# An edge-attention layer: keys first with gathers started early, values projected between the logits, operands of the sum read from the accumulator banks

## The edit

Keys alone are projected first, then the queries; the casts of the query parts go to ScalarE. x is written to memory, and its place takes 10 of the 16 buffers for key rows, so that the first 16 gathers of keys can run beside the projection of the queries. The values are projected within the stage of the logits, one tile after every eighth pair, and TensorE's loop over the pairs is unrolled: it loads each pair's tile from a table instead of running one loop for each tile. The first 16 gathers of values run in the softmax stage, where x is also read back. In the stage of the sum, VectorE reads the probabilities and the lane numbers from the accumulator banks.

```diff
...
+        x_dram = dram("x_kept", (P, T, D))
...
-                        sp.dma_start(k_dram[t * P:(t + 1) * P, :], kvs[:, t % 2, 0]).then_inc(put[t % 2], 16)
-                        sp.dma_start(v_dram[t * P:(t + 1) * P, :], kvs[:, t % 2, 1]).then_inc(put[t % 2], 16)
+                        sp.wait_ge(k_kept, t + 1)
+                        sp.dma_start(k_dram[t * P:(t + 1) * P, :], ks[:, t % 2]).then_inc(put[t % 2], 16)
                     for b in range(2):
-                        sp.wait_ge(put[b], 16 * T)
+                        sp.wait_ge(put[b], 16 * (T // 2))
+
+                @block.gpsimd
+                def _(pool):
+                    pool.wait_ge(idx_made, 1)
+                    pool.wait_ge(x_put, 16)
+                    for b in range(2):
+                        pool.wait_ge(put[b], 16 * (T // 2))
+                    for n in range(R * G):
+                        nc.gpsimd.indirect_dma_start(out=kg(n), out_offset=None, in_=k_dram,
+                                                     in_offset=bass.IndirectOffsetOnAxis(ap=idx[:, n:n + 1], axis=0)).then_inc(k_ld[n // G], 16)
...
-                    pe.wait_ge(ld, 96)
-                    for t in range(T):
-                        for i in range(3):
-                            if t >= 2:
-                                pe.wait_ge(kept, 3 * (t - 2) + i + 1)
-                            for k in range(K):
-                                last = nc.tensor.matmul(bank[0:P, 3 * (t % 2) + i, :], xT[:, k, t * P:(t + 1) * P], ws[:, i, k, :], start=(k == 0), stop=(k == K - 1))
-                            last.then_inc(made, 1)
-                        for j in batches[t]:
...
+                    pe.wait_ge(ld[0], 32)
+                    for t in range(T):
+                        if t >= 2:
+                            pe.wait_ge(k_kept, t - 1)
+                        for k in range(K):
+                            last = nc.tensor.matmul(bank[0:P, t % 2, :], xT[:, k, t * P:(t + 1) * P], ws[:, 0, k, :], start=(k == 0), stop=(k == K - 1))
+                        last.then_inc(k_made, 1)
+                        turn(t)
+                    pe.wait_ge(ld[1], 32)
+                    for t in range(T):
+                        if t >= 2:
+                            pe.wait_ge(rest[0], t - 1)
+                        for k in range(K):
+                            last = nc.tensor.matmul(bank[0:P, 2 + t % 2, :], xT[:, k, t * P:(t + 1) * P], ws[:, 1, k, :], start=(k == 0), stop=(k == K - 1))
+                        last.then_inc(q_made, 1)
+                        turn(T + t)
...
+                    for t in range(T):
+                        keep(t)
+                    for t in range(T + 2):
+                        if t < T:
+                            keep(T + t)
+                        for i in range(3):
+                            if 0 <= t - i < T:
+                                act.wait_ge(rest[i], t - i + 1)
+                                nc.scalar.copy(q3[:, i, t - i], qf[:, (t - i) % 3]).then_inc(part[i], 1)
...
+                    nc.vector.tensor_copy(bound, bounds[0:1, 1:T]).then_inc(tiled, 1)
+                    dve.wait_ge(tiled, 1)
+                    nc.vector.tensor_tensor(past, iota[0:1, 0:PAIRS].unsqueeze(1).to_broadcast([1, T - 1, PAIRS]),
+                                            bound.unsqueeze(2).to_broadcast([1, T - 1, PAIRS]), ALU.is_ge).then_inc(tiled, 1)
+                    dve.wait_ge(tiled, 2)
+                    nc.vector.tensor_reduce(qf[0:1, 1, 0:PAIRS], past.rearrange("p t n -> p n t"), X, ALU.add).then_inc(tiled, 1)
+                    dve.wait_ge(tiled, 3)
+                    nc.vector.tensor_scalar(tile_of[:], qf[0:1, 1, 0:PAIRS], float(D), None, ALU.mult).then_inc(tiled, 1)
...
+                    nc.vector.tensor_copy(idx[:], recs[:, 0:R * G, 1]).then_inc(idx_made, 1)
...
-                            dst = qf[:, 0] if i == 0 else kvs[:, t % 2, i - 1]
-                            nc.vector.tensor_tensor(dst, bank[0:P, 3 * (t % 2) + i, :], bs[:, i], ALU.add).then_inc(kept, 1)
-                        dve.wait_ge(kept, 3 * t + 1)
-                        chain(nc.vector.tensor_copy(q3[:, 0, t], qf[:, 0]))
-                        chain(nc.vector.tensor_tensor(qf[:, 1], qf[:, 0], q3[:, 0, t], ALU.subtract))
-                        chain(nc.vector.tensor_copy(q3[:, 1, t], qf[:, 1]))
-                        chain(nc.vector.tensor_tensor(qf[:, 0], qf[:, 1], q3[:, 1, t], ALU.subtract))
-                        chain(nc.vector.tensor_copy(q3[:, 2, t], qf[:, 0]))
...
+                        dve.wait_ge(k_made, t + 1)
+                        if t >= 2:
+                            dve.wait_ge(put[t % 2], 16 * (t // 2))
+                        nc.vector.tensor_tensor(ks[:, t % 2], bank[0:P, t % 2, :], bs[:, 0], ALU.add).then_inc(k_kept, 1)
+                    dve.wait_ge(ld[1], 32)
+                    for t in range(T + 2):
+                        if t < T:
+                            mark(T + t)
+                            dve.wait_ge(q_made, t + 1)
+                            if t >= 3:
+                                dve.wait_ge(part[2], t - 2)
+                            nc.vector.tensor_tensor(qf[:, t % 3], bank[0:P, 2 + t % 2, :], bs[:, 1], ALU.add).then_inc(rest[0], 1)
+                        for i in range(1, 3):
+                            if 0 <= t - i < T:
+                                dve.wait_ge(part[i - 1], t - i + 1)
+                                v = qf[:, (t - i) % 3]
+                                nc.vector.tensor_tensor(v, v, q3[:, i - 1, t - i], ALU.subtract).then_inc(rest[i], 1)
...
+            wv_ld, v_made, v_kept = sem("wv_loaded"), sem("v_made"), sem("v_kept")
+            v_put = [sem(f"v_put{b}") for b in range(2)]
+            v_pairs = [8 * t + 6 for t in range(T)]
...
+                    for t in range(T):
+                        sp.wait_ge(v_kept, t + 1)
+                        sp.dma_start(v_dram[t * P:(t + 1) * P, :], vs[:, t % 2]).then_inc(v_put[t % 2], 16)
+                    for b in range(2):
+                        sp.wait_ge(v_put[b], 16 * (T // 2))
...
+                    with pool.Fori(0, SC // (R * G) - 1) as i:
+                        for h in range(R):
+                            pool.wait_ge(idx_made[h], i + 1)
+                            pool.sem_inc(gone, 1)
+                            for g in range(G):
+                                nc.gpsimd.indirect_dma_start(out=kg(h * G + g), out_offset=None, in_=k_dram,
+                                                             in_offset=bass.IndirectOffsetOnAxis(ap=idx[:, h * G + g:h * G + g + 1], axis=0)).then_inc(k_ld[h], 16)
...
-                    for t in range(T):
-                        with pe.Fori(edge_pairs[t], edge_pairs[t + 1]) as n:
-                            for h in range(2):
-                                pe.wait_ge(multiplied, n * 2 + (h + 1))
-                                for i in range(3):
-                                    last = nc.tensor.matmul(bank[:, h, :], wT[:, bass.ds(n * (2 * S) + h * S, S)], q3[:, i, t, :], start=(i == 0), stop=(i == 2))
-                                last.then_inc(q_made, 1)
+                    for n in range(PAIRS):
+                        if n in v_pairs:
+                            t = v_pairs.index(n)
+                            if t == 0:
+                                pe.wait_ge(wv_ld, 32)
+                            if t >= 2:
+                                pe.wait_ge(v_kept, t - 1)
+                            for k in range(K):
+                                last = nc.tensor.matmul(bank[0:P, 5 + t % 2, :], xT[:, k, t * P:(t + 1) * P], wv[:, k, :], start=(k == 0), stop=(k == K - 1))
+                            last.then_inc(v_made, 1)
+                        first = pe.value_load(tile_of[0:1, n:n + 1], min_val=0, max_val=(T - 1) * D)
+                        for h in range(2):
+                            pe.wait_ge(multiplied, 2 * n + h + 1)
+                            for i in range(3):
+                                last = nc.tensor.matmul(bank[:, h, :], wT[:, (2 * n + h) * S:(2 * n + h + 1) * S], qs[:, i, bass.ds(first, D)], start=(i == 0), stop=(i == 2))
+                            last.then_inc(q_made, 1)
...
+                                if n % 2 and n // 2 - 1 in v_pairs:
+                                    t = v_pairs.index(n // 2 - 1)
+                                    if t == 0:
+                                        dve.wait_ge(wv_ld, 32)
+                                    dve.wait_ge(v_made, t + 1)
+                                    if t >= 2:
+                                        dve.wait_ge(v_put[t % 2], 16 * (t // 2))
+                                    nc.vector.tensor_tensor(vs[:, t % 2], bank[0:P, 5 + t % 2, :], bv[:], ALU.add).then_inc(v_kept, 1)
...
+                def _(sp):
+                    sp.dma_start(x[:], x_dram).then_inc(x_ld, 16)
```

(179 more changed lines are left out.)

17 lines of the change are left out of this document (6 added, 11 removed).

## What the kernel has to compute

```python
q = (x @ Wq + bq).reshape(n, H, DK)
k = (x @ Wk + bk).reshape(n, H, DK)
v = (x @ Wv + bv).reshape(n, H, DK)
logits = jnp.einsum('ehd,ehd->eh', q[rows] * scale, k[cols]) + att_bias
row_max = jax.ops.segment_max(logits, rows, num_segments=n)
p = jnp.exp(logits - row_max[rows])
denom = jax.ops.segment_sum(p, rows, num_segments=n)
att = p / denom[rows]
y = jax.ops.segment_sum(att[:, :, None] * v[cols], rows, num_segments=n)
out = y.reshape(n, H * DK) @ Wo + bo
```

## Baseline

| what | value |
|---|---|
| time, median of 3 runs | 2995.66 us (2991.04 to 2997.43) |
| the profiled execution's own time | 3002.28 us |
| its span | 3000.5 us |
| TensorE busy | 2130.2 us (71%) |
| VectorE busy | 1448.1 us (48%) |
| ScalarE busy | 681.0 us (23%) |
| GpSimd busy | 625.0 us (21%) |
| mean granted TensorE clock | 0.851 of full |
| moved by DMA | 237.26 MB, mean 79 GB/s |

### One profiled run, no edit

The page is one execution under the profiler, slowest core; times in us unless marked ns, Lnnn a source line. Parts: engine busy times, 40 slices in busy tenths (PEclk is TensorE's granted clock), DMA queues, the critical chain, the costliest instruction groups (busy, mean ns, idle before and its releaser), DMA issues. The chain is left out here.

```text
span 3000.5 us, 29263 instructions
## 1 busy us (share of the span) xinstructions
PE 2130.2 (71%) x8347; PEld 1126.5 (38%) x8347; DVE 1448.1 (48%) x3126; ACT 681.0 (23%) x2527; POOL 625.0 (21%) x603
## 2 busy tenths in 40 slices
PE   5651987478396664788779999985571995695572
PEld 4651454255242111333334444332351452352352
DVE  8861973201456887676444655644105015405311
ACT  4520101031114884222112233330020101100120
POOL 2775000300204772777100000000101000000101
PEclk9995998569698996899889999987576997797576
DMA  5350100334414774666210000000443000000243
GB/s 93 76 183 17 50 34 1 111 119 144 131 42 131 209 209 88 192 194 194 53 56 8 1 1 1 1 1 27 149 149 98 7 0 19 32 0 7 77 128 130
DMA packets 142229, 237.26 MB, mean 79 GB/s; under 512 B 50599, under 2 KB 68873, under 8 KB 142126
## 3 DMA queue, kind: packets, MB, share of 16 engines
q0 software_dynamic: 51104, 113.76, 14.1%
q1 hardware_dynamic: 74692, 94.58, 10.7%
q10 hardware_dynamic: 16330, 27.69, 2.8%
HBM read 186.17 MB, written 49.72 MB: 79 GB/s over the span
## 5 line engine op out<-in xcount | busy, mean ns | idle before, releaser
L862 POOL DMA_INDIRECT x_slots<-xn,pos_i x40 | 47.5, 1187 | 1508.9 <-DVE pos_i L999 1497.7
L1458 PE MATMUL bank<-pv,w 128*125 128x512 f32 x352 | 191.1, 659 | 39.4 <-DVE pv L1489 39.3
L1222 POOL DMA_INDIRECT kg<-k_rows,idx x176 | 171.2, 973 | 208.4 <-issue 205.7
L610 PE MATMUL bank<-ident,xn 125*128 125x125 f32 x280 | 55.0, 361 | 211.9 <-DVE xn L579 193.2
L1277 PE MATMUL bank<-q,wT 125*128 125x512 bf16 x528 | 150.3, 399 | 74.8 <-DVE prod L1314 74.7
L1222 POOL DMA_INDIRECT vg<-v_rows,idx x176 | 182.0, 1034 | 99.1 <-issue 92.1
L1784 DVE TENSOR_REDUCE mxp<-bank 125x1 f32<-125x500 f32 (+1 forms) x240 | 123.7, 584 | 161.6 <-PE bank L1666 161.6
L141 POOL DMA_INDIRECT edge_table<-rec,pos_i x157 | 166.2, 1059 | 105.9 <-DVE pos_i L445 55.7
L1259 ACT ACTIVATE prod<-prod 128x64 f32<-128x64 f32 x704 | 171.0, 244 | 39.9 <-DVE prod L1314 39.1
L1031 DVE COPY ys<-bank 128x512 f32<-128x512 f32 x52 | 36.0, 692 | 298.2 <-PE bank L917 295.0
L1873 PE MATMUL bank<-A,xn 125*128 125x500 f32 (+1 forms) x480 | 168.3, 512 | 1.8 <-PEq L552 1.8
(11 more groups left out here) (436 smaller groups left out, 3765.1 us busy)
## 6 DMA issues: line engine op xcount, KB each, us to landing
xs<-x_slots SPq DMA_DIRECT2D x34, 512.0 KB, 3.7
y_slots<-ys SPq DMA_DIRECT2D x52, 256.0 KB, 2.3
row<-edge_keys SPq DMA_DIRECT2D x20, 512.0 KB, 5.1
x_slots<-blank SPq DMA_DIRECT2D x14, 512.0 KB, 8.1
w1s<-in_L_ffn_W_dram ACTq DMA_DIRECT2D x12, 512.0 KB, 4.3
w2s<-in_L_ffn_W_dram ACTq DMA_DIRECT2D x12, 512.0 KB, 6.1
count_matrix<-A SPq DMA_DIRECT2D x10, 610.4 KB
A<-count_matrix ACTq DMA_DIRECT2D x10, 610.4 KB
```

Source lines behind the costliest of these rows:

```text
L1222: nc.gpsimd.indirect_dma_start(out=into[:, h * G + g, :], out_offset=None, in_=source, in_offset=bass.IndirectOffsetOnAxis(ap=index[:, h * ...
L1458: nc.tensor.matmul(y, w[:, h], pv[:, h], start=False, stop=False, skip_group_check=True).then_inc(used[h], 1)
```

## Forecast, written ahead of the run

TensorE was taken to bound the edge layer's projection, GpSimd's gathers its logits and sum. Projection -55, logits -9, sum -27 and softmax +2 gave -89 us: 2908 us, range 2886 to 2938.

## Measured

New time over old: 0.9855, so faster.

| | before | changed |
|---|---|---|
| time, median | 2993.54 us (2991.04 to 2997.43) | 2950.1 us (2948.35 to 2952.34) |
| ratio, 95% interval | 1 | 0.9855 (0.9843 to 0.9866) |
| span of the profiled execution | 3000.5 us | 2946.4 us |

What follows compares the result with a forecast made beforehand.

Steps and rivals of the forecast that it cites:

- The price of a matmul: Projection on TensorE: 240 matmuls busy 107.6 us, so 0.45 us each.
- A key round: Projection: ten key rounds of 4 x 0.45 + 0.6 = 2.4 us each, 24 us.
- The query rounds: Projection: VectorE becomes the limit, about 3.3 us plus handshakes in each of twelve rounds, 41 us.
- -9 was forecast: Logits stage: some 220 us instead of 225, and with the setup's dropped register loads together -9 us.
- The part of the forecast that rests on the setup: Logits: the setup drops TensorE's eleven register loads, which held the start 6.5 us, 0.6 a load.
- the value tile: Logits: ten value tiles of 1.8 us on TensorE, with two banks of lead, hold VectorE perhaps 1.5 us each.
- The floor of the gathers: Logits: the 160 gathers left need 160 x 1.26 + 13 = 214 us.
- the loads of each pair's tile number into a register hide: Logits, TensorE: the 88 loads of tiles should mostly hide behind the multiply that TensorE waits for.
- should fit: Softmax: reading x back should fit beside this stage, at +2 us.
- -27 was forecast: Sum stage: the gathers' 216 us, above VectorE's path of about 200, instead of 244 us.
- 1.27 us a gather: Sum: gathers take 1.27 us each instead of 1.34, as 160 x 1.27 + 13 = 216 us.
- The other 16 us of the forecast: Sum: the first 16 gathers lie in the softmax, leaving 160 instead of 176; this part of the -27 us.

## Afterwards

### Why the prediction was wrong in size

**The main cause of the outcome.** The kernel gains 43 us, 44 in the edge layer. It comes from three parts: the value projection leaves the first stage (-34.5 us there; put back alone, the first stage takes 128.3 us instead of 93.9 and the kernel 2980.94 us), VectorE reads the sum's operands from the accumulator banks (-14.7), and the sum is another 9.6 us shorter, which fits the 16 gathers of values that have gone out before it starts but was not run alone. Against it stand 13.5 us in the softmax and 1.1 in the logits. The forecast was faster, 2908 us with a range of 2886 to 2938; the direction held, the time lies outside. Of the edge layer's 45 us that did not come, 20.5 are the projection's, 11.5 the softmax's, 10 the logits' and 3 the sum's.

**The price of a matmul was misread: most of the miss in the projection.** The prediction divided 107.6 us by 240 rows of the profile and took four for a tile, 1.8 us. 240 rows over 30 tiles are eight for a tile: the trace holds two records for one 32-bit matmul, and ten value tiles by themselves take 34.55 us, 3.46 each. A key round takes 3.95 us instead of 2.4, which makes 15 us in ten rounds. "FP8 and Floating Point Precision" of the Trainium skill (TensorE Precision Notes) says that true FP32 takes four passes through the array. The trace agrees: where the ten value tiles ran by themselves, at a granted clock of 1.00 (2.4 GHz), the two records of a call took 0.86 us; in the logits before the change, at the same clock, three bf16 matmuls of as many columns took 0.82 us, 0.38 for one by itself and 0.22 for each more, a quarter.

**The query rounds are still TensorE's.** The prediction made VectorE the limit there, with rounds of about 3.3 us. After the change VectorE waits 12.0 us for TensorE in them, with rounds of 3.95 us. The 41 us forecast for them came close to the 45 measured although the limit was another engine: that is luck.

**What the store of x does to the keys was not in the sum.** VectorE waits 9.2 us until the first rows of keys have landed behind the 2.5 MB of x. With x not moved at all the wait is gone and the first stage is 6.4 us shorter.

**The logits: -9 was forecast, +1.1 measured.** The part of the forecast that rests on the setup came: without TensorE's eleven register loads VectorE's first multiply starts 9.9 us into the stage instead of 14.7. The loop from its first to its last multiply did not get shorter. 220 us were forecast for it, with the gathers done at 214, and it took 229.3, where it was 223.5 before. The term that was mis-sized most is again the value tile: its eight records outlast the two banks that TensorE may be ahead, and VectorE stood 25.7 us in all, up to 2.4 a tile, where 1.5 a tile was said, 15 in all. The floor of the gathers was put too low as well: with the value matmuls spread out the stops fell from 25.7 to 2.7 us, but the waits for gathers came back with 18 us and the loop still took 224.0; with the value projection put back into the first stage it took 222.0, and the logits 237.1, 6.2 less than before the change. So sending 16 gathers ahead is worth little here: they save 16 x 1.26 = 20 us of issue, but the next gather needs a buffer that VectorE has consumed, so GpSimd resumes 15.1 us into the stage, where it started 1.4 us into it before: 20 - 13.7 = 6 us. That the loads of each pair's tile number into a register hide was right: doubling them added 4.6 us to the stage, not 53.

**The softmax: "should fit" was wrong by 11 us.** The prediction gave 2 us to reading x back beside this stage, and nothing to the 16 gathers of values there. Both move data at the same time: from 1136 to 1166 us the gathers took 40.4% of the 16 DMA engines' time and the read of x 25.8%. A gather landed after 7.9 us at the median, where it was 3.8 without the trip of x; the last one's data moved until about 1173 us, and VectorE, done at 1160.8, went on at 1175.0. Taking away the wait for x changed nothing (41.5 us against 40.6); taking away its traffic shortened the stage to 31.6 us. That the block ends with the landing of the last gather is read from these times, and not shown; the trace names no gather as the releaser. As built, the early gathers of values and the read of x beside them lengthen the softmax by 13.5 us, and the sum gains at most 9.6 for them. A kernel without the early gathers of values was not run, nor one that reads x back at another place.

**The sum came out near, in part by luck.** -27 was forecast and -24.3 came. The prediction took 1.27 us a gather without saying why it should fall from 1.34; that step was worth 11 of its 27 us and measured 14.7. With the operands back in SBUF the gathers are 1.348 us apart and the stage takes 251.6 us instead of 236.9: the banks are what shortened them. The other 16 us of the forecast, for 16 gathers fewer, came as 9.6.

### What to carry to other kernels

Count the records that one call of a 32-bit matmul leaves in a trace before a row's mean becomes the price of the call: here two, and half the price was taken. A ring of buffers that is filled ahead gains only what the consumer's delay leaves: take the start of the refill, not of the first fill (20 us of gathers sent ahead gained 6). And a transfer moved "beside" a stage is priced by what moves at the same time: here 2.5 MB of x made gathers land after 7.9 us instead of 3.8, and the stage was 9 us longer.

### What the runs showed of the hardware

A gather of GpSimd is stretched by what VectorE reads at that time, and the sum's gathers are quicker for that reason. Two scans of the same length follow each other in the softmax, the first with one input in a bank, the second with both in SBUF; here they are with the gathers beside them (timeline of the changed kernel):

```profile
1136.89 3.09 DVE L1479 TENSOR_TENSOR_SCAN seg<-bT,bank 128x1408 f32<-128x1408 f32 x1 [1.92 <-PE bank L1439]
...
1139.13 0.95 POOL L1433 DMA_INDIRECT vg<-v_rows,idx  x1 [0.30 <-issue]
1140.01 3.09 DVE L1480 TENSOR_TENSOR_SCAN seg<-bT,seg 128x1408 f32<-128x1408 f32 x1
1140.39 3.47 POOL L1433 DMA_INDIRECT vg<-v_rows,idx  x1 [0.30 <-issue]
```

The gather beside the first takes 0.95 us, the one beside the second 3.47. In the sum the mark (the instruction that marks the row of each edge) is itself slower from a bank, 0.35 us instead of 0.29. The stage is still 14.7 us shorter than with the same operands read from SBUF, since the gathers start 1.257 us apart instead of 1.348, 14.4 us over the stage, and their longest falls from 1452 to 957 ns. "SBUF — State Buffer" of the Trainium skill (Who interferes with whom) says that a VectorE instruction with two SBUF inputs contends with a GpSimd instruction that reads SBUF, and one with a single SBUF input outside the two-port modes does not. The traces agree in both places: 0.95 against 3.47 us, and 1.257 against 1.348. Which of the sum's two instructions, the mark or the weighting, stretches its gathers was not separated.
